# Splitting the first score set around two feed-forward products in a two-layer retention kernel

### Which function is being tuned?

```python
for i in range(N_LAYERS):
    ln_x = layer_norm(x, ln1_g[i], ln1_b[i])
    p = ln_x @ proj_w[i] + proj_b[i]
    q, k, v, xo = jnp.split(p, 4, axis=-1)
    ...
    scores = jnp.einsum('bhld,bhmd->bhlm', q, k) * D[None]
    ret = jnp.einsum('bhlm,bhmd->bhld', scores, v)
    ...
    ret = ret * jax.nn.silu(xo)
    ret = ret @ reto_w[i] + reto_b[i]
    x = x + ret
    h = layer_norm(x, ln2_g[i], ln2_b[i])
    h = jax.nn.gelu(h @ ffn1_w[i] + ffn1_b[i], approximate=False) @ ffn2_w[i] + ffn2_b[i]
    x = x + h
return layer_norm(x, lnf_g, lnf_b)
```

### Which lines change?

`scores` takes a tile in place of a pair. TensorE computes tile 0 behind `ffn1([0, 1])`, then `ffn1([2])` and `ffn1([3])`, then tile 1, then `ffn2`, then tiles 2 and 3. The semaphore `scored` is still raised once for a pair, behind its second tile; the waits ahead of the first tile of each pair are the same as before. No other engine's program differs.

```diff
--- before.py
+++ after.py
@@ -400,24 +400,24 @@
                                               start=True, stop=True, skip_group_check=True)
                     mm.then_inc(signed, 1)
 
-                def scores(pair):
-                    if pair == 0:
+                def scores(t):
+                    pair, n = t // PAIR, t % PAIR
+                    if t == 0:
                         pe.wait_ge(kx_act, r.count(1, 1))
                         pe.wait_ge(kx_dve, r.count(1, 1))
                         pe.wait_ge(half_ok, r.count(1, 1))
                         pe.wait_ge(tanh_ok, r.count(1, 1))
-                    else:
-                        pe.wait_ge(masked, r.count(TILES, pair * PAIR))
-                    for n in range(PAIR):
-                        t = pair * PAIR + n
-                        for c in range(CHUNKS):
-                            at, w = n * S_TILE + S_AT[c], DEPTH[c]
-                            for g in range(QUAD):
-                                mm = nc.tensor.matmul(
-                                    R[g][:, at:at + w], kx[quad(g), t * CHUNKS + c, :, :],
-                                    q_in[quad(g), t, c * CHUNK:c * CHUNK + w],
-                                    start=True, stop=True, skip_group_check=True)
-                    mm.then_inc(scored, 1)
+                    elif t == PAIR:
+                        pe.wait_ge(masked, r.count(TILES, PAIR))
+                    for c in range(CHUNKS):
+                        at, w = n * S_TILE + S_AT[c], DEPTH[c]
+                        for g in range(QUAD):
+                            mm = nc.tensor.matmul(
+                                R[g][:, at:at + w], kx[quad(g), t * CHUNKS + c, :, :],
+                                q_in[quad(g), t, c * CHUNK:c * CHUNK + w],
+                                start=True, stop=True, skip_group_check=True)
+                    if n == PAIR - 1:
+                        mm.then_inc(scored, 1)
 
                 def retention(t):
                     if t == 0:
@@ -496,10 +496,14 @@
                 if has_f:
                     ffn1([2])
                     ffn1([3])
+                if has_r:
+                    scores(1)
+                if has_f:
                     for t in range(TILES):
                         ffn2(t)
                 if has_r:
-                    scores(1)
+                    scores(2)
+                    scores(3)
                     retention(0)
                     retention(1)
                     retention(2)
```

### What did one profiled run look like?

One profiled execution on the slowest core, in us unless ns is written; L12 is line 12 of the kernel. 1 busy time (PEld: TensorE's weight loads), 2 busy tenths in 40 slices (PEclk: granted clock), 3 DMA queues, 4 the chain that ended last, 5 costly groups with the idle time before them and its releaser, 6 DMA issues.

```text
span 835.7 us, 34704 instructions
## 1 busy us (share of the span) xinstructions
PE 740.8 (89%) x15040; PEld 619.7 (74%) x15040; DVE 675.8 (81%) x2197; ACT 422.7 (51%) x946; POOL 347.2 (42%) x356
## 2 busy tenths in 40 slices
PE   4899998999899999999999899899989899999973
PEld 3778777878777777777778777777877777777762
DVE  6777688887988887787997879888798887978756
ACT  2355664455456443565454456545546545456610
POOL 6412234442634344253452534444263443526341
PEclk9799999999999998999999999999999999999996
DMA  4010000010000100001000100000000000000000
GB/s 156 3 29 3 2 3 3 4 27 3 28 2 3 28 3 27 3 2 28 18 12 3 28 3 28 3 2 28 3 29 3 2 29 2 28 3 15 2 15 25
DMA packets 19479, 13.34 MB, mean 16 GB/s; under 512 B 768, under 2 KB 18560, under 8 KB 19328
## 3 DMA queue, kind: packets, MB, share of 16 engines
q1 hardware_dynamic: 17600, 9.54, 3.8%
q10 hardware_dynamic: 1728, 1.59, 0.6%
HBM read 6.93 MB, written 4.19 MB: 13 GB/s over the span
## 4 chain that ended last, share of the span: by engine, by line
PE 61%; DVE 21%; ACT 9%; issue 7%; POOL 2%; DMA 1%; DVEq 0%; ACTq 0%; POOLq 0%
PE F L457 15%; PE R L416 15%; DVE Z L669 7%; ACT hid L597 5%; PE RET L446 4%; PE F L295 4%; ACT z_h L531 3%; PE RET L437 3%; DVE kx L787 3%; PE F L303 3%; PE R L299 3%; PE R L303 2%; PE F L299 2%; PE F L296 2%; DVE S L821 2%
## 5 line engine op out<-in xcount | busy, mean ns | idle before, releaser
L997 POOL TENSOR_TENSOR rs<-vv,power 128x4 f32<-128x4 f32 (+1 forms) x144 | 124.8, 892 | 423.0 <-DVE vv L675 352.9
L582 ACT COPY vx<-vt 32x128 f32<-32x128 f32 x512 | 150.7, 294 | 8.1 <-DVE hbias L720 2.5
L457 PEld LDWEIGHTS F<-w,hid 128*128 128x128 f32 x1024 | 118.5, 194 | 39.3 <-ACT hid L597 39.3
L457 PE MATMUL F<-w,hid 128*128 128x128 f32 x1024 | 124.6, 281 | 24.9 <-ACT hid L597 24.9
L416 PEld LDWEIGHTS R<-q_in,kx 32*128 32x128 f32 x4096 | 122.7, 189 | 27.1 <-issue 20.8
L531 ACT ACTIVATE z_h<-F 128x512 fp32r<-128x512 f32 x64 | 37.9, 593 | 204.2 <-PE F L303 204.2
L416 PE MATMUL R<-q_in,kx 32*128 32x64 f32 (+1 forms) x4096 | 129.1, 274 | 11.3 <-DVE half_state L803 8.9
L597 ACT ACTIVATE hid<-F,f1bias 128x512 f32<-128x512 f32 x128 | 84.5, 685 | 80.0 <-PE F L299 79.7
L821 DVE TENSOR_TENSOR S<-R,con 128x768 f32<-128x768 f32 x128 | 116.6, 953 | 6.2 <-PE R L416 6.0
L993 POOL TENSOR_TENSOR X<-X,row 128x512 f32<-128x512 f32 x64 | 82.2, 1285 | 23.0 <-DVE Z L669 23.0
L669 DVE TENSOR_SCALAR Z<-X,mv,rs 128x128 f32<-128x128 f32 x192 | 67.8, 414 | 5.0 <-POOL rs L997 0.5
(11 more groups left out here) (110 smaller groups left out, 1378.7 us busy)
## 6 DMA issues: line engine op xcount, KB each, us to landing
xin<-x_dram SPq DMA_DIRECT2D x16, 256.0 KB, 3.4
out_dram<-OUT SPq DMA_DIRECT2D x16, 256.0 KB, 2.4
w<-ffn_w_dram ACTq DMA_DIRECT2D x2, 512.0 KB, 7.3
wp<-proj_w_dram ACTq DMA_DIRECT2D x1, 512.0 KB, 4.9
row<-rows_dram SPq DMA_DIRECT2D x1, 512.0 KB, 9.2
con<-consts_dram SPq DMA_DIRECT2D x1, 418.0 KB, 5.3
wo_in<-reto_w_dram SPq DMA_DIRECT2D x1, 128.0 KB, 6.2
ws_in<-sign_w_dram SPq DMA_DIRECT2D x1, 64.0 KB, 6.7
```

The lines of the kernel that those rows point to most:

```text
L457: mm = nc.tensor.matmul(F2[:, t * P:(t + 1) * P], hid[:, c, t, :], w2[:, fly, c, :], start=(c == 0), stop=(c == HC - 1), skip_group_check= ...
L582: ins = nc.scalar.copy(vx[j * CHUNK:(j + 1) * CHUNK, :, c, :, j * DH:(j + 1) * DH], v[:, :, :, j, :])
L997: nc.gpsimd.tensor_tensor(dst, src, power[:, 0:dst.shape[1]], ALU.pow).then_inc(done, 1)
```

### How long did it take before?

| what | value |
|---|---|
| time, median of 3 (range) | 840.39 us (840.28 to 841.57) |
| the profiled execution | 837.45 us, span 835.7 us |
| mean granted TensorE clock | 0.976 of full speed |
| busy: TensorE matmul / weight load | 740.8 us (89%) / 619.7 us (74%) |
| busy: VectorE / ScalarE / GpSimd | 675.8 (81%) / 422.7 (51%) / 347.2 us (42%) |
| chain that ended last | PE 61%, DVE 21%, ACT 9%, issue 7%, POOL 2% |

### Faster or slower?

New time over old: 0.9734, so faster.

| what | before | after |
|---|---|---|
| time, median of 4 runs (range) | 840.98 us (840.28 to 841.99) | 819.75 us (817.85 to 819.80) |
| ratio, 95% interval | | 0.9734 (0.9698 to 0.9771) |
| profiled execution; its span | 837.45 us; 835.7 us | 819.8 us; 818.0 us |
| mean granted clock in the profile | 0.976 | 0.974 |
| chain that ended last | PE 61%, DVE 21%, ACT 9% | PE 58%, DVE 28%, ACT 4% |

The change made the kernel 21.2 us faster.

What follows compares the result with a forecast made beforehand. TensorE, held up by its own order, was taken to stand on the chain at the second products; 840.4 minus 24.9 of waits plus about 1 us gave 816.5, predicted as 817 us, range 809 to 829.

Steps and rivals of the forecast that it cites:

- What the gain is: TensorE ahead of the second products: half the scores, about 0.96 us, fills the wait for quarter 3, 24.9 us per run.
- The second products start 0.78 us earlier: TensorE, nearly every one of 32 turns: tile 1's scores fill the 0.78 us wait for quarter 3, 24.9 us in all.
- the statement that no work is added: TensorE's moved scores: half the score set changes place, about 0.96 us, with no work added or removed.
- About 1 us where VectorE's slack of 0.74 us is shorter: VectorE's wait for the second products: where its 0.74 us is shorter than the gain, about 1 us is added back.
- The later masks cost nothing: Masks of tiles 0 and 1: signal about 1.5 us later; VectorE busy in one turn, inside its 4.23 us wait in the other.
- The way to end slower: VectorE's normalise ahead of the transposes: 0.97 us more every turn through GpSimd's adds, 30 us lost, 846 us; slower chance 0.04.

Runs made afterwards that it cites:

- the whole set behind: Changed kernel with both tiles of the first score set behind the first products of quarters 2 and 3, nothing split; 826.41 us, ratio 0.9810.

### Why was the prediction right?

817 us was forecast, 819.75 us measured, inside 809 to 829 us. The direction and the mechanism of the gain were right. Two terms of the sum, 840.4 - 24.9 + 1, were off, both to the optimistic side: by what the traces show they are 21.8 and 2.7 us, which gives 821.3 us. That the measured time lies 1.5 us below this is not the prediction's merit; low-clock stretches, which differ from run to run, are of that size.

- **What the gain is: right.** The prediction said that half of the first score set, put behind quarter 3's first product, would fill TensorE's wait for quarter 3's GELU. That wait fell from 24.9 to 0.8 us over the run. With tile 1's scores put between quarters 2 and 3 instead, the split and the early GELU stayed, the 24.9 us came back, and the gain was gone: 856.0 us against 841.7 us before on that chip, and 852.7 against 842.6 us in the two runs with the same mean clock of 0.970. The filled wait is the main cause of the 21.2 us.
- **"The second products start 0.78 us earlier", 24.9 us in all: a little too large.** It was 0.72 us in each undisturbed turn (4.36 to 3.64 us from first scores to second products) and 0.21 us in the first, 21.8 us over 31 turns. The recorded wait was no exact measure, since by starts the hole was 0.94 us, and the statement that no work is added missed the split's price of about 0.22 us a turn: a score set cut in two takes 2 x 1.02 us for 1.91 us, and the step into the second piece takes 0.33 us where the pace is 0.23 us. The Trainium skill, TensorEngine Tiling (Array Packing), section Tiling Modes, says that changing the tiling mode, not just the tile, drains TensorE; the trace agrees that such a change costs, 0.33 us a turn for two more of them in the kernel with tile 1's scores between quarters 2 and 3, without showing the drain itself.
- **"About 1 us where VectorE's slack of 0.74 us is shorter": the wrong step.** The prediction took 1 us off the gain because VectorE, in one kind of turn, waits only 0.74 us for the second products. That slack was just used up (VectorE came to the feed-forward's result with no wait), and without GpSimd's add it cost nothing, as below. What cost time was a collision that the prediction had named only for the normalise: in six turns a 0.17 us VectorE operation ran into a 1.27 us GpSimd add and took 0.87 us, and the stretch behind it grew by 0.66 us, 4.0 us in all. With that add left out of the changed kernel the operation took 0.17 us and the stretch 6.95 us again, and the kernel 812.5 us; the kernel before without it took 842.6 us against 841.7 us, no change. The Trainium skill, SBUF — State Buffer, section Who interferes with whom, says that a VectorE operation in a two-port mode and a GpSimd operation take turns on a shared port pair, and the one that comes second is fully blocked. The trace agrees as far as the hold goes, the operation ending 0.02 us after the add; that the operation is in such a mode no trace here shows.
- **The later masks cost nothing: right.** The masks of tiles 0 and 1 wait for a signal that comes behind tile 1's scores. In one kind of turn they now wait 1.58 us and VectorE still waits 1.85 us for the second products after them; in the other kind VectorE is busy with a norm until 409.0 us, and the masks wait for nothing. In every turn whose masks wait, 0.82 us or more of wait for the second products is left behind them.
- **The way to end slower did not come.** For that, GpSimd's adds would have had to stretch VectorE's normalise ahead of the transposes by 0.97 us in every turn; it took 2.07 us in one kind of turn and 3.04 us in the other, and the same two turns now have 2.06 and 3.02 us.

The account: 21.8 us won ahead of the second products and 2.7 us lost behind them (4.0 us in the six turns, some 1.3 us won in others) make 19.1 us at even clock. The traces differ by 22.0 us from the first scores to the last transposes; the remaining 3 us are low-clock stretches that the profiled run of the kernel before happened to have more of. The spans differ by only 17.7 us. Of the 4.3 us between, 1.2 us are behind the last transposes, and 3.2 us are ahead of those first scores, which the profiled run of before reached at 45.3 us and that of the changed kernel at 48.5 us. The change has no part in the latter: VectorE's very first normalise took 1.12 us in that one run and 4.17 us in all five other traces, one of which is the kernel before without GpSimd's add. Before and after:

```profile
8.50 1.12 DVE L669 TENSOR_SCALAR Z<-xin,mv,rs 128x128 f32<-128x128 f32 x4 [1.20 <-POOL rs L997]
```

```profile
8.47 4.17 DVE L673 TENSOR_SCALAR Z<-xin,mv,rs 128x128 f32<-128x128 f32 x4 [1.20 <-POOL rs L1001]
```

Why it was short there stays open. That profiled run, 837.45 us, is also 2.8 to 4.5 us below the four others of its kernel (840.28 to 841.99 us).

### What carries over to other kernels?

A wait of the bounding engine that recurs in every turn is worth nearly its length if independent work that is already there can be moved into it; look at what the moved work's consumers do meanwhile, as here 1.6 us of delay fell into a wait of 4.23 us. Cutting a set of small-tile matmuls in two is not free: here the cut cost 0.22 us a turn in one place and 0.33 us in another, for steps between small and full tiles; ask whether the whole set in the new place does nearly as well (here 826.4 us without the cut). Part of an engine's earlier finish can be given back where it now overlaps another engine that did not move: here VectorE ran into a GpSimd add by 0.7 us in six turns, which gave back 4.0 us.

### What did the runs show of the hardware?

- The 128x4 VectorE operation of 0.17 us took 0.87 us under a GpSimd add in the changed kernel and 0.98 us with the whole set behind, where VectorE came to it sooner against the same add; in the kernel before it came 0.10 us ahead of the add's recorded end and took 0.17 us. In both kernels that hold it, it ends 0.02 us after the add: what it pays is the rest of the add, not a share of a bandwidth.
- On one chip, 13 runs of the kernel before went from 838.55 us at a mean granted clock of 0.976 to 848.10 us at 0.961. Differences under 10 us between two kernels need that number beside them, or the stretches of undisturbed turns. From the second turn on, the one from first scores to second products repeats within 0.02 us in each trace here (4.36 us in both kernels that keep the old order); the one from the scores of tile 2 to the transposes differs from turn to turn (5.7 to 8.0 us in the kernel before).
